# Fetching two gathered tiles of a chunk row by row on ScalarE and SyncE

## What was changed

The tile 95 of each chunk but the last, and the tile 47 of each chunk but the first, are no longer gathered by GpSimd. ScalarE fetches the first with 128 transfers of one row each, whose source address it takes from a register, after it has finished a node block; SyncE fetches the second the same way, 22 rows behind the loads of each pair. They land in two side buffers, and ScalarE copies each to its place when that buffer of the ring is free. VectorE's waits are changed to fit. The rows' indices come from two small inputs.

```diff
+SIDE_CHUNKS = CHUNKS - 1
+SIDE_TILE = CHUNK_TILES - 1
+SIDE_PARTS = 4
+SYNC_TILE = SIDE_TILE // 2
 ...
+    side = k["ahead"][:, 0:2 * FEAT]
+    SIDE_ROWS = P // SIDE_PARTS
+    sync_side = k["back"][:, 0:2 * FEAT]
+    ROWS_A_PAIR = -(-P // CHUNK_PAIRS)
 ... SyncE
+        def fetch_rows(c, first_row):
+            rows = min(ROWS_A_PAIR, P - first_row)
+            sp.reg_load(row_regs[:rows], k["sync_idx"][0:1, bass.DynSlice(c * P + first_row, rows)])
+            for u in range(rows):
+                t = first_row + u
+                row = sp.snap(row_regs[u], min_val=0, max_val=NODES - 1)
+                sp.dma_start(sync_side[t:t + 1, :], k["kv_table"][bass.DynSlice(row, 1), :])\
+                  .then_inc(sync_in[t // SIDE_ROWS], 16)
 ...
                 sp.dma_start(by_group(w[e]), k["ea"][bass.DynSlice(first_group, 2), :, :].rearrange("g p n -> p g n"))\
                   .then_inc(w_in[e], 16)
                 sp.reg_add(due, due, 1)
+                if i < 2 and older:
+                    fetch_rows(c - 1, (CHUNK_PAIRS - 2 + i) * ROWS_A_PAIR)
+                    if i == 1:
+                        sp.reg_add(sync_done, sync_done, 1)
+                if i >= 2 and newer:
+                    if i == 2:
+                        wait_here(sp, sync_copied, sp.snap(sync_done) + 1, sp_gate)
+                    fetch_rows(c, (i - 2) * ROWS_A_PAIR)
 ... GpSimd
-                if tile >= TILES:
+                if tile >= TILES or (tile % CHUNK_TILES == SIDE_TILE and tile < SIDE_CHUNKS * CHUNK_TILES):
+                    continue
+                if tile % CHUNK_TILES == SYNC_TILE and tile >= CHUNK_TILES:
                     continue
 ... ScalarE
+        def fetch_side(c):
+            wait_here(act, side_copied, act.snap(side_done) + 1, act_gate)
+            for t in range(P):
+                if t % SIDE_ROWS == 0:
+                    act.reg_load(row_regs, k["side_idx"][0:1, bass.DynSlice(c * P + t, SIDE_ROWS)])
+                row = act.snap(row_regs[t % SIDE_ROWS], min_val=0, max_val=NODES - 1)
+                act.dma_start(side[t:t + 1, :], k["kv_table"][bass.DynSlice(row, 1), :]).then_inc(side_in[t // SIDE_ROWS], 16)
+
+        def copy_side(c):
+            wait_here(act, msg_made, act.snap(done) + (c * CHUNK_PAIRS + CHUNK_PAIRS), act_gate)
+            for i in range(SIDE_PARTS):
+                wait_here(act, side_in[i], act.snap(side_done) * (16 * SIDE_ROWS) + 16 * SIDE_ROWS, act_gate)
+            act.activation(kv[(CHUNK_PAIRS - 1) % BUFS][:, PAIR_TILES - 1, :], side, ACT.Copy).then_inc(side_copied, 1)
+            act.reg_add(side_done, side_done, 1)
+
+        def copy_sync_side(c):
+            wait_here(act, msg_made, act.snap(done) + c * CHUNK_PAIRS + BUFS, act_gate)
+            for i in range(SIDE_PARTS):
+                wait_here(act, sync_in[i], act.snap(sync_done) * (16 * SIDE_ROWS) + 16 * SIDE_ROWS, act_gate)
+            act.activation(kv[SIDE_BUF][:, PAIR_TILES - 1, :], sync_side, ACT.Copy).then_inc(sync_copied, 1)
+            act.reg_add(sync_done, sync_done, 1)
 ...
         with act.Fori(0, passes) as r:
-            with act.Fori(0, CHUNKS - 1) as s:
+            fetch_side(0)
+            copy_side(0)
+            with act.Fori(0, CHUNKS - 2) as s:
+                copy_sync_side(s + 1)
                 finish(s, s * CHUNK_PAIRS + CHUNK_PAIRS)
+                fetch_side(s + 1)
+                copy_side(s + 1)
+            copy_sync_side(CHUNKS - 1)
+            finish(CHUNKS - 2, (CHUNKS - 1) * CHUNK_PAIRS)
 ... VectorE
-                dve.wait_ge(kv_in[buf], 16 * PAIR_TILES * ((long_uses if buf == 0 else short_uses) + i // BUFS + 1))
+                if buf == SIDE_BUF:
+                    by_sync = i + 1 == BUFS and not first_chunk
+                    by_side = i + 1 == CHUNK_PAIRS
+                    dve.wait_ge(kv_in[buf], side_rows + 16 * (PAIR_TILES * (i // BUFS + 1) - by_side - (not first_chunk)))
+                    if by_sync:
+                        wait_here(dve, sync_copied, dve.snap(sync_due) + 2, dve_gate)
+                    if by_side:
+                        wait_here(dve, side_copied, dve.snap(side_due) + 2, dve_gate)
+                else:
+                    dve.wait_ge(kv_in[buf], 16 * PAIR_TILES * ((long_uses if buf == 0 else short_uses) + i // BUFS + 1))
```

More of the change, by code:

```diff
@@ L97, in wait_here, with program @@
     eng.sem_inc(gate, 1)
-def program(nc, xT, xpad, src_idx0, src_tile, dst_tile, dst_row, dst_runs, base_rep, last_rep, base_row,
+def program(nc, xT, xpad, src_idx0, src_tile, side_src, sync_src, dst_tile, dst_row, dst_runs, base_rep, last_rep, base_row,
             ea_turned, ea, ew, w_linT, w_lin, att, w_edge, att_edge, wqkvT, rows, fin_row, ident, iota, node_of, own_tile, sel, sel_heads, fold,
@@ L131, in program @@
     idx1 = den_cols[:, 0:GROUPS1 * GROUP].bitcast(I32)
+    side_idx, sync_idx = (den_cols[0:1, GROUPS1 * GROUP + i * SIDE_CHUNKS * P:GROUPS1 * GROUP + (i + 1) * SIDE_CHUNKS * P].bitcast(I32)
+                          for i in range(2))
     we_att = sb("we_att", [P, GROUP * HEADS0])
@@ L333, in program @@
         x_table=x_table, ai_table=ai_table, q_table=q_table, kv_table=kv_table, xpad=xpad,
-        ai_out=ai_out, src_idx0=src_idx0, src_tile=src_tile, dst_row=dst_row, dst_runs=dst_runs, ea_turned=ea_turned,
+        ai_out=ai_out, src_idx0=src_idx0, src_tile=src_tile, side_src=side_src, sync_src=sync_src, dst_row=dst_row, dst_runs=dst_runs, ea_turned=ea_turned,
         ea=ea, ew=ew, x1_table=x1_table, fin_sb=fin_sb, rows_sb=rows_sb, w_sb=w_sb, out=out, ident_sb=ident_sb, iota_sb=iota_sb,
@@ L338, in program @@
         rhs0=rhs0, raw_rows=raw_rows, raw_in=raw_in, prologue_over=prologue_over, ahead=ahead, back=back, score=score,
-        we_att=we_att, ring=ring, idx0=idx0, idx_all=idx_all, idx0_in=idx0_in, idx1=idx1, work=work, dst_all=dst_all, dst_pair=dst_pair, psum=psum, bank=bank, wide=wide)
+        we_att=we_att, ring=ring, idx0=idx0, idx_all=idx_all, idx0_in=idx0_in, idx1=idx1, side_idx=side_idx, sync_idx=sync_idx, work=work, dst_all=dst_all, dst_pair=dst_pair, psum=psum, bank=bank, wide=wide)
     first = layer0(nc, S, sb, shared)
@@ L1279, in layer1 @@
     by_group = lambda t: t.rearrange("p (u c) -> p u c", u=2)
+    side = k["ahead"][:, 0:2 * FEAT]
+    SIDE_ROWS = P // SIDE_PARTS
+    side_idx_in = S("side_idx_in")
+    side_in = [S(f"side_in{i}") for i in range(SIDE_PARTS)]
+    side_copied = S("side_copied")
+    sync_side = k["back"][:, 0:2 * FEAT]
+    sync_idx_in = S("sync_idx_in")
+    sync_in = [S(f"sync_in{i}") for i in range(SIDE_PARTS)]
+    sync_copied = S("sync_copied")
     edge_w_in = S("edge_w_in")
@@ L1313, in layer1 @@
     MSG_CREDIT = BUFS
+    SIDE_BUF = (CHUNK_PAIRS - 1) % BUFS
+    ROWS_A_PAIR = -(-P // CHUNK_PAIRS)
+    assert SYNC_TILE == BUFS * PAIR_TILES - 1
+    assert SIDE_BUF == BUFS - 1 and SIDE_TILE == CHUNK_PAIRS * PAIR_TILES - 1 and TAIL_PAIRS < CHUNK_PAIRS
     def on_sync(sp):
@@ L1319, in on_sync, with chunk @@
         regs = [sp.alloc_register(f"sp_base1{u}") for u in range(CHUNK_GROUPS)]
-        def chunk(c, pairs):
+        sync_done = counter(sp, "sp_side1")
+        row_regs = [sp.alloc_register(f"sp_row1{u}") for u in range(ROWS_A_PAIR)]
+        def fetch_rows(c, first_row):
[6 more added lines that the diff above has]
+                  .then_inc(sync_in[t // SIDE_ROWS], 16)
+        def chunk(c, pairs, older=False, newer=False):
             sp.reg_load(regs[:2 * pairs], k["base_sb"][0:1, bass.DynSlice(CHUNK_GROUPS * c, 2 * pairs)])
@@ L1338, in chunk @@
                 sp.reg_add(due, due, 1)
+                if i < 2 and older:
[6 more added lines that the diff above has]
+                    fetch_rows(c, (i - 2) * ROWS_A_PAIR)
         wait_here(sp, msg_made, MSG_CREDIT, sp_gate)
         sp.dma_start(idx, k["src_tile"]).then_inc(idx_in, 16)
+        sp.dma_start(k["sync_idx"], k["sync_src"]).then_inc(sync_idx_in, 16)
+        sp.sem_inc(sync_copied, 1)
+        sp.wait_ge(sync_idx_in, 16)
         sp.wait_ge(k["first_over"], 1)
@@ L1346, in on_sync @@
             wait_here(sp, base_moved, r + 1, sp_gate)
-            with sp.Fori(0, CHUNKS - 1) as c:
-                chunk(c, CHUNK_PAIRS)
-            chunk(CHUNKS - 1, TAIL_PAIRS)
+            chunk(0, CHUNK_PAIRS, newer=True)
+            with sp.Fori(1, CHUNKS - 1) as c:
+                chunk(c, CHUNK_PAIRS, older=True, newer=True)
+            chunk(CHUNKS - 1, TAIL_PAIRS, older=True)
     def on_gpsimd(pool):
@@ L1458, in on_scalar @@
         fin_reg = act.alloc_register("act_fin1")
+        side_done = counter(act, "act_side1")
+        sync_done = counter(act, "act_sync_side1")
+        row_regs = [act.alloc_register(f"act_row1{u}") for u in range(SIDE_ROWS)]
+        act.dma_start(k["side_idx"], k["side_src"]).then_inc(side_idx_in, 16)
         for credit, n in ((x1_used, 1), (fin_turned, 1), (rows_made, 1), (written, 16)):
@@ L1482, in finish @@
                 act.reg_add(fin_visit, fin_visit, 1)
```

(24 more changed lines are left out.)

## The program it belongs to

```python
q = (x @ Wq.T).reshape(n, 8, 16)
k = (x @ Wk.T).reshape(n, 8, 16)
v = (x @ Wv.T).reshape(n, 8, 16)
q_i = q[dst]
k_j = k[src]              # the gather by source: one row of 2 * 128 floats an edge
v_j = v[src]
w = w_ij.reshape(-1, 8, 16)
alpha = jnp.sum(q_i * w * k_j, axis=-1) / jnp.sqrt(jnp.float32(16))
alpha = alpha * cutoff
out = jax.ops.segment_sum(alpha[..., None] * v_j, dst, num_segments=n)
# outside: x = layernorm(x + out)
```

## The kernel as it stood

| | us |
|---|---|
| median of 3 runs | 4976.21 (4971.74 to 4978.19) |
| profiled execution, its own time | 4976.67 |
| span of its trace | 4974.8 |
| TensorE busy: matmuls, weight loads | 2063.0, 1713.2 |
| VectorE busy | 2557.3 |
| GpSimd busy | 3061.1 |
| ScalarE busy | 253.0 |
| granted TensorE clock, mean | 0.573 of full speed |

### Profiler output for the unedited kernel

One profiled execution on the slowest core, in us unless ns is written; L12 is line 12 of the kernel. 1 busy time (PEld: TensorE's weight loads), 2 busy tenths in 40 slices (PEclk: granted clock), 3 DMA queues, 4 the chain that ended last, 5 costly groups with the idle time before them and its releaser, 6 DMA issues.

```text
span 4974.8 us, 43409 instructions
## 1 busy us (share of the span) xinstructions
PE 2063.0 (41%) x10559; PEld 1713.2 (34%) x10559; DVE 2557.3 (51%) x4266; ACT 253.0 (5%) x644; POOL 3061.1 (62%) x3231
## 2 busy tenths in 40 slices
PE   2344444444544444444533334334334333333434
PEld 1233333323333333333323334333333333333333
DVE  1244444445454544445455565565556556555555
ACT  0000000000000000000010000000000000000000
POOL 6266666666666666666626666666666666666664
PEclk6566666666666666666655555555555555555555
DMA  5233443333343333333425555555555555555554
GB/s 136 76 103 105 115 116 106 101 98 112 99 117 117 107 103 102 100 112 108 117 90 189 179 190 189 182 187 185 185 183 189 188 180 189 191 179 186 191 179 134
DMA packets 359060, 710.61 MB, mean 143 GB/s; under 512 B 128675, under 2 KB 215972, under 8 KB 345828
## 3 DMA queue, kind: packets, MB, share of 16 engines
q0 software_dynamic: 128960, 323.63, 22.8%
q1 hardware_dynamic: 184200, 355.51, 20.9%
q10 hardware_dynamic: 45852, 30.97, 2.0%
HBM read 682.05 MB, written 27.79 MB: 143 GB/s over the span
## 4 chain that ended last, share of the span: by engine, by line
another core or an unknown queue 37%; issue 23%; DVEq 14%; DVE 14%; PE 7%; ACT 2%; SPq 1%; DMA 1%; POOL 1%; ACTq 0%; POOLq 0%
DVEq L1616 4%; DVE psum L1607 4%; DVEq L1620 4%; DVE work L1521 4%; PE psum L710 3%; DVEq L1628 2%; DVEq L1579 1%; ACT work L831 1%; PE psum L717 1%; DVE psum L1617 1%; POOL ring L595 0%; ACT work L866 0%; DVEq L1230 0%; DVEq L1232 0%
## 5 line engine op out<-in xcount | busy, mean ns | idle before, releaser
L595 POOL DMA_INDIRECT ring<-x_table,idx_all x1584 | 1503.2, 949 | 954.5 <-issue 460.6
L1369 POOL DMA_INDIRECT ring<-kv_table,den_cols x1516 | 1437.3, 948 | 777.9 <-issue 433.6
L1404 PE MATMUL psum<-work,ring 128*128 128x42 f32 x3200 | 705.6, 419 | 433.4 <-issue 412.5
L1404 PEld LDWEIGHTS psum<-work,ring 128*128 128x128 f32 x3200 | 690.8, 332 | 461.2 <-issue 438.9
L710 PE MATMUL psum<-work 128*42 128x132 f32 x3232 | 600.8, 362 | 79.9 <-issue 68.1
L1397 PE MATMUL psum<-ring,work 126*128 126x128 bf16 x1616 | 190.6, 312 | 1031.9 <-DVE ring L1613 997.1
L710 PEld LDWEIGHTS psum<-work 128*42 128x42 f32 x3232 | 492.3, 160 | 156.2 <-issue 81.2
L1397 PEld LDWEIGHTS psum<-ring,work 126*128 126x128 bf16 x1616 | 164.0, 145 | 1047.8 <-DVE ring L1613 1012.4
L1531 DVE TENSOR_TENSOR sumT<-sumT,psum 128x42 f32 x202 | 39.2, 194 | 841.4 <-remote 838.1
L954 DVE TENSOR_TENSOR work<-dst_pair,psum 126x1024 bf16<-126x1024 int32 x204 | 249.2, 1221 | 212.6 <-issue 124.3
L1066 DVE TENSOR_TENSOR sumT<-sumT,psum 128x42 f32 x202 | 40.2, 199 | 478.8 <-PE psum L718 427.8
(11 more groups left out here) (214 smaller groups left out, 2017.0 us busy)
## 6 DMA issues: line engine op xcount, KB each, us to landing
dst_pair<-dst_row_dram SPq DMA_DIRECT2D x204, 512.0 KB
dst_pair<-dst_row_dram SPq DMA_DIRECT2D x101, 1024.0 KB
ring<-ea_dram SPq DMA_DIRECT2D x101, 1024.0 KB
ring<-x_table,idx_all POOLq DMA_INDIRECT x1584
ring<-kv_table,den_cols POOLq DMA_INDIRECT x1516
ea_pair<-ea_turned_dram SPq DMA_DIRECT2D x102, 128.0 KB
kv_table<-work ACTq DMA_DIRECT2D x16, 512.0 KB
ring<-q_table SPq DMA_DIRECT2D x202, 31.5 KB
```

What stands on the lines that cost most here:

```text
L595: pool.indirect_dma_start(x_rows[:, h * CHUNK_TILES + t, :], None, k["x_table"], bass.IndirectOffsetOnAxis(idx[h][:, t:t + 1], 0))\
L1369: pool.indirect_dma_start(kv[p % BUFS][:, t, :], None, k["kv_table"][0:NODES + WIN, :], bass.IndirectOffsetOnAxis(index[:, tile:tile + 1], ...
L1404: last = pe.matmul(sum_ps[u], message[e][:, u * GROUP + t, :], onehot[e][:, u * GROUP + t, :], start=t == 0, stop=t == GROUP - 1)
```

## Expected

The prediction took a ring of TensorE and VectorE, 23.3 us per pair, as the bound. Gain about 0 from fewer gathers, added transfers that fit, and few extra waits summed to 0, perhaps +2 us: 4978 us, range 4966 to 5160.

## Timing with the edit

Slower: a run takes 10.4% more time than it did.

The kernel with the change takes 5487.83 us (median of 8 runs, 5485.39 to 5508.75), the kernel before beside it 4976.21 us (8 runs): the ratio is 1.1036, with a 95% interval of 1.1023 to 1.1050, so it is 511.6 us slower. The forecast was 4978 us, which is no change within 0.2%, with a range of 4966 to 5160.

The account below looks back on a forecast made before the run.

Parts of the forecast that it names:

- The price of a row: ScalarE, second layer: 0.54 us per single-row issue, so 69 us for 128 rows plus some 10 us, which fits.
- SyncE fits: SyncE's queue, each pair: 22 rows take 12 us, so the loads behind go out still 16 us before use.
- The sums take 14.2 us of TensorE, and the gathers are off the path: Second layer, each pair: alternating loads and matmuls (6.90 and 7.05 us) set the pace with VectorE; GpSimd's gathers wait 3.55 us.
- The forecast of 0 for the gain: GpSimd, second layer: dropping two of a chunk's 96 gathers (2.5 us per six pairs) only lengthens its wait; gain about 0.
- The way to slower that was named: ScalarE's tile: rows priced like window loads (two in 2.09 us), 37 us late per chunk, about 5,570 us; slower: chance 0.35.

## Looking back

### Why the prediction was wrong

**The main cause.** The change puts 4,096 one-row transfers on the two queues on which SyncE and ScalarE issue, and their instructions take longer beside GpSimd's dense stream of gathers. A row takes 0.40 to 0.42 us while GpSimd's gathers are quiet, and 0.90 (ScalarE) and 0.92 us (SyncE) in the mean over the layer, since single instructions of the queue last 0.70 us or more beside the gathers. SyncE's rows stand ahead of the next pair's loads, so VectorE's one-hot has 1205.7 us of idle time ahead of it where it had 36.4. ScalarE's 128 rows take 121 us a chunk in the mean. With as many bytes and the same copies and waits, but one transfer of neighbouring rows per fetch, the kernel took 4932.20 us, 46 us below the kernel before; with the single rows it took 5487.83, so their issue costs 555.6 us. With only a quarter of the gathers left, the rows and their copies cost 85 us (4371.91 against 4286.47).

**The balance.** VectorE's idle time from 2,600 us on, summed from each trace, moves as the time does. The last column adds up, over the pairs, how long after the listed end of the last of TensorE's sum matmuls its signal comes:

| kernel | time less the kernel before, us | idle less the kernel before, us | sums' signals late, us |
|---|---|---|---|
| before | 0 | 0 (1009) | 713 |
| the change | +511.6 | +518 | 165 |
| SyncE's rows alone | +320.5 | +323 | 119 |
| ScalarE's rows alone | +416.9 | +420 | 596 |
| one transfer per fetch | -46.0 | -41 | 664 |
| rows, a quarter of the gathers | -606.3 | -599 | 4 |
| kernel before, a quarter of the gathers | -691.0 | -680 | 4 |

The new waits of the changed kernel are far larger than 511 us: 1205.7 - 36.4 = 1169 at the one-hot and 140.4 - 3.5 = 137 at the multiply behind it. Against them the idle time before the add of the sums falls from 841 to 45 us, because the pairs are longer, the gathers run ahead of the sums, and the sums' signal comes on time more often. The three together make 510 us. The two tiles' prices don't add up either (320.5 + 416.9 is over 511.6): while one queue holds VectorE up, the other catches up. VectorE's wait for ScalarE's copy is 671.9 us with ScalarE's rows alone and 113.0 us with both.

**The price of a row, mis-sized.** The forecast took 0.54 us from two issues on ScalarE in the first layer and got 69 us for 128 rows, and some 10 for register loads and landing, where about 100 us were free before VectorE needs the tile. The mean was 0.90 us a row in the changed kernel and 0.97 with ScalarE's rows alone, and the 128 rows took 121 and 124 us in the mean, which doesn't fit. For a queue left alone the price was rather too high (0.40 us was measured). But the second layer's own issues had shown the delay: two window loads took 2.11 us in the median in the kernel before (0.90 to 4.91), and 0.89 us when three quarters of the gathers were left out. The step that failed is this term: a price read in another stage than the one in which the work is to go.

**SyncE fits, said the forecast: it did not.** 22 rows were put at 12 us. In the kernel with SyncE's rows alone they averaged 22 x 0.92 = 20.2 us, and a term was left out: the load of 22 row numbers into registers at L1345, 3.0 us in the mean and up to 4.7. With 2.3 us for the pair's own loads (from the end of the rows at 3521.6 to 3523.9 in that run) that is 25.5 us, above the 23.3 us of a pair. SyncE became the pace, and its tile alone cost 320.5 us.

**"The sums take 14.2 us of TensorE, and the gathers are off the path."** Only the 14.2 us are in the trace, and they do not come from the sums alone. The forecast read the weight loads and matmuls of a pair's sums as alternating, 6.90 plus 7.05 us. They overlap: with a quarter of the gathers the matmuls are listed as long as before, 7.05 us, and the add comes 7.2 us after the start of the sums. In the kernel before it comes 14.4 us after, and the 7.28 us between the listed end and the signal are delay that comes with the gathers. So the gather stream was on the path all along. Issuing only a quarter of it took 691.0 us off the kernel before, and the two tiles a chunk that the change takes from it are worth 46.0 us when they come back cheaply. The forecast of 0 for the gain was wrong as well; it was small beside the cost.

**The way to slower that was named**, a row at 1.05 us on ScalarE and 5,570 us, was right in kind and near in size, the size in part by luck. It named one queue of two, and in the changed kernel the wait is mostly at the other: 1205.7 us of idle time ahead of the one-hot against 140.4 ahead of the multiply that reads ScalarE's tile. With ScalarE's rows alone, the case it describes, the kernel took 5395.09 us. It was priced from issues of the very stage and deserved more weight than the 0.54 us from the first layer.

The Trainium skill, "DMA: Bandwidth & Descriptors", section "Issuing engines are not separate DMA queues", says that issuing from several engines saves only the sequencer's time to initiate a DMA, "which is usually small relative to the DMA itself". For rows of 1 KB the issue is not small against the moving of the data: in a chunk of ScalarE's rows in the changed kernel the packet that carries a row took 0.05 us in the median, and issuing it took 0.40 us at best. The 2048 rows added 4,098 packets to SyncE's queue (188,298 against 184,200), two for each row.

**What stays open.** Why a dense gather stream lengthens register copies and transfers on SyncE's and ScalarE's queues to 0.70 us, and holds back the sums' signal by 7.3 us, is not shown. That both come with it is shown by the runs with a quarter of the gathers. It is not the packets' mere presence: with a quarter of the gathers, rows issued beside gather packets took 0.47 to 0.49 us in the mean. Nor is it the loading of the longer program: 56 of the 1,650 long instructions overlap a packet of the instruction queue, and that queue moved 206 packets with a quarter of the gathers, where the long instructions are gone, against 215. Issuing fewer gathers also takes away their bytes, and no run separates the two. Whether the sums themselves run slower or only their signal is late was not tried.

### What to carry to other kernels

Moving a gather from GpSimd to single-row transfers trades one issue of 1.25 us for 128 of at least 0.40 us each; take the price of an issue from the stage and beside the traffic it will meet, add the register loads, and look at what stands behind the rows in that queue's order. A queue that also carries the next step's loads must have its whole cycle below the pace, here 23.3 us. And when a signal comes later than the work it stands for is listed to end, ask what else ran in that gap before calling the engine busy: here the gap came with the gathers, 713 us in all, and it was larger than the whole loss by the change.

### What the runs showed of the hardware that was not expected

- Beside back-to-back gathers (one each 1.25 us) instructions of SyncE's and ScalarE's queues last 0.70 us, some of them twice that, register copies too: 838 and 812 of 6144 in the changed kernel, 9 and 14 with a quarter of the gathers.
- TensorE's signal behind 32 matmuls listed in 7.05 us came 7.28 us after their listed end with 10 gathers beside them, and, in the changed kernel, 0.01 us after it with 3 or fewer.
- Loading 22 registers (18 in every sixth pair) from SBUF took SyncE 3.0 us in the mean with its rows alone and 3.1 us with a quarter of the gathers, so this is no part of the delay by the gathers; loading 12 took 0.94 us.
